# Cross products of one tile on ScalarE and GpSimd, W2's permutation over two phases, four q buffers

## The chip, the cores and the metric

The program runs on one NeuronCore of one Trainium2 chip. Its engines work beside each other, each in the order of its own instruction list, and wait for one another by semaphores: TensorE (PE in the profile, its weight loads PEld), VectorE (DVE), ScalarE (ACT), GpSimd (POOL) and SyncE (SP), which here only issues DMAs. The metric is the time of one execution on the device in microseconds (us). The kernel before takes 627.04 us, the median of three runs.

## What is computed

The reference, cut to what matters (B=4 blocks of S=512 rows, D=512, H=2048):

```python
x = x + xattn(_layernorm(x), ctx_2048)      # block by block
x = x + ffn(_layernorm(x), W1, W2, W3)

def xattn(x, weight):                        # weight is the context
    xq = quant_dequant_act_1x128(x)          # fp8 e4m3 grid, one scale per row and 128 columns
    wq = quant_dequant_weight_128x128(weight)  # one scale per 128x128 block
    return jnp.einsum('emk,enk->emn', xq, wq)

def ffn(x, W1, W2, W3):
    hidden = jax.nn.silu(x @ W1.T) * (x @ W3.T)
    hidden = fwht(hidden)                    # Walsh-Hadamard transform over H, / sqrt(H)
    return hidden @ W2.T
```

## The kernel before

**Tiles.** A block b (0 to 3) has TI=4 row tiles i of 128 rows; D is cut into KC=4 pieces, H into HC=16. All four blocks go one after the other through the same stages, with W1, W2 and W3 held in SBUF.

**Cross product.** Context rows and normalised x rows are put on the fp8 grid in units u=0..7 (0 to 3 context tiles, 4 to 7 x tiles). A unit is three VectorE instructions (`quantise`, L702, L705, L708, into `zb`/`mb`; an x unit has `x_max` L735 and `x_scales` L685 to L691 ahead of it) and two on GpSimd (`round_tile`, L636 and L640, into one of two `qb` buffers), then a DMA transpose from SyncE's queue (`turn_q`) into `qt_ctx` or `qt_x`. `product(b, g)` (L369) multiplies for row tile g // 4 and piece g % 4 into one of two `ps_x` banks; `add_product` (L765) takes it off with four VectorE instructions (256 of them are in the whole program), scaled by `coef`, which `block_scales` (L752) makes from all x scales of the block. A product must wait until the product two before it has been added. After a tile's four products come `y_stats`, `root_z` on GpSimd, `z_offset`, `high_z` on ScalarE, `low_z` (L787) and the DMA transpose `turn_z`.

**Gate phase** of a block: for j=0..15 twelve matmuls for the gate (`ps_g`) and twelve for the linear part (`ps_u`), both L376; `silu` on ScalarE (L548), `hidden` on VectorE (L818), `high_h` on ScalarE (L555), `hidden_low` on VectorE (L825). TensorE is two steps ahead at most.

**Down phase**: for each row tile i, 16 pieces c of three matmuls (L420), then `store(b, i)` on VectorE (L867). Tile i waits for the store of tile i - 2. In the first one piece c also waits for `low_w2(c)`.

**What is done for the next block.** In the gate phases of blocks 1 and 2 VectorE prepares the next block (context units at j=1, 2, x units at j=4 to 7, `block_scales` at j=8), and from j=`G_FROM`=8 TensorE puts two products behind each j. For block 1 this is done in block 0's gate phase, and its 16 products stand in block 0's down phase (`FIRST_DOWN_PRODUCTS`).

**The weights, once.** At the start W2 is transposed (`turn_w2`), multiplied by the Hadamard matrix (`mix_w2`, L347), copied out by ScalarE (`stage_w2`, `store_w2`), written to DRAM and read back in another order (`write_mixed`, `read_mixed`), multiplied once more (`fold_w2`, L357) and copied into place (`place_w2`, L486). W1 and W3 come in through a ring, two steps ahead of their use in block 0's gate phase: `norm_w13`, `scales_w13`, `high_w13` (L502), `low_w13` (L810), a DMA transpose. W2's final scales need peaks over all partitions: `weight_peaks` on VectorE (L845), one all-reduce on GpSimd (`gpeaks`, L669), `weight_scales` on VectorE, and after them the sixteen pairs `high_w2` (ScalarE, L540) and `low_w2` (VectorE, L830).

**Order.** It is written out by hand: each engine's block of the program lists its helpers in turn, with the numbers j, t and c in the conditions as places.

## Time and profile before

| what | us |
|---|---|
| median of 3 runs (lowest, highest) | 627.04 (626.31, 629.36) |
| the profiled execution, timed as a whole | 625.52 |
| its span in the profile | 623.7 |
| TensorE busy | 570.9 (92% of the span) |
| VectorE busy | 366.6 (59%) |
| ScalarE busy | 203.1 (33%) |
| GpSimd busy | 109.6 (18%) |

The span is the time from the first to the last instruction of the profile, and 1.8 us lie around it. A line of a timeline gives start, duration, engine, source line, operation and, in brackets, the idle time ahead of it and what ended it.

### The profile page before, as it was taken

Reading aid. Unit: us, or ns where it says so; the run is one execution under the profiler, and the core shown is the slowest. Engines: PE = TensorE matmul, PEld = TensorE weight load, DVE = VectorE, ACT = ScalarE, POOL = GpSimd, SP = SyncE. Lnnn points to the kernel's source line nnn. Section 1 sums busy time; section 2 is a strip of 40 time slices with the busy share of each in tenths; the row PEclk is TensorE's granted clock in tenths of the full one; section 3 lists DMA queues with packets and bytes.
Section 4 is the critical chain, followed back from the end, with each engine's and each line's share of the span. In section 5 each row is a group of like instructions: output and inputs, shape, how many; then the busy total and the mean of one; then the engine's idle time right before and its main releaser. Section 6 shows DMA issues by size and latency. Waiting matters only on the chain.

```text
span 623.7 us, 7010 instructions
## 1 busy us (share of the span) xinstructions
PE 570.9 (92%) x2498; PEld 253.6 (41%) x2498; DVE 366.6 (59%) x846; ACT 203.1 (33%) x346; POOL 109.6 (18%) x93
## 2 busy tenths in 40 slices
PE   3796499997779999998999999979999999999997
PEld 1442134443323444433444444434444444444443
DVE  6796838998969938787674048787741022222100
ACT  1864568786453211332222011322240022222000
POOL 2561100333400105450000016430000000000000
PEclk9998779998989999998999999989999999999999
DMA  8998769887710241030004021010012000000000
GB/s 297 305 285 267 185 169 197 189 180 152 193 19 18 52 117 35 17 94 8 1 1 85 35 84 35 8 26 1 1 34 68 34 2 1 0 1 0 18 17 35
DMA packets 91074, 50.92 MB, mean 82 GB/s; under 512 B 69792, under 2 KB 78240, under 8 KB 90528
## 3 DMA queue, kind: packets, MB, share of 16 engines
q1 hardware_dynamic: 82208, 42.09, 27.5%
q10 hardware_dynamic: 8832, 8.39, 4.5%
q8 instruction: 20, 0.33, 0.2%
q14 instruction: 14, 0.11, 0.1%
HBM read 25.30 MB, written 8.39 MB: 54 GB/s over the span
## 4 chain that ended last, share of the span: by engine, by line
PE 52%; DVE 13%; issue 4%; ACT 2%; POOL 0%; ACTq 0%; DVEq 0%
PE ps_d L420 25%; PE ps_u L376 14%; PE ps_g L376 12%; DVE zb L702 2%; DVE hid L818 2%; DVE mb L705 2%; PE ps_x L369 1%; DVE x_sb L765 1%; ACT h_hi L555 1%; ACT zb L512 1%; DVE xamax L735 1%; DVE bn L718 1%; DVE h_lo L825 1%; DVE w2s L830 1%; DVE xsafe L685 0%
## 5 line engine op out<-in xcount | busy, mean ns | idle before, releaser
L376 PE MATMUL ps_g<-zt,w 128*128 128x512 f16 x768 | 179.9, 385 | 8.8 <-DMA w<-wn 7.9
L376 PE MATMUL ps_u<-zt,w 128*128 128x512 f16 x768 | 179.0, 383 | 0.4 <-DVE hid L818 0.4
L420 PE MATMUL ps_d<-w2s,h_hi 128*128 128x512 f16 x512 | 153.5, 381 | 4.5 <-DVE w2s L830 4.1
L376 PEld LDWEIGHTS ps_g<-zt,w 128*128 128x128 f16 x768 | 75.5, 99 | 104.9 <-DMA w<-wn 10.9
L376 PEld LDWEIGHTS ps_u<-zt,w 128*128 128x128 f16 x768 | 75.5, 99 | 94.3 <-issue 4.1
L420 PE MATMUL ps_d<-w2s,h_lo 128*128 128x512 f16 x256 | 97.8, 382 | 0.0
L555 ACT CAST h_hi<-hid 128x512 f16<-128x512 f32 x64 | 39.5, 617 | 174.6 <-DVE hid L818 174.6
L818 DVE SCALAR_TENSOR_TENSOR hid<-hid,hid_sc,ps_u 128x512 f32<-128x512 f32 x64 | 47.6, 744 | 76.1 <-PE ps_u L376 76.0
L548 ACT ACTIVATE hid<-ps_g,silu_sc 128x512 f32<-128x512 f32 x64 | 43.5, 679 | 108.8 <-PE ps_g L376 108.8
L420 PEld LDWEIGHTS ps_d<-w2s,h_hi 128*128 128x128 f16 x512 | 49.6, 98 | 67.6 <-issue 9.6
L765 DVE SCALAR_TENSOR_TENSOR x_sb<-ps_x,coef,x_sb 128x128 f32<-128x128 f32 x256 | 70.0, 343 | 3.1 <-PE ps_x L369 2.8
L825 DVE TENSOR_TENSOR h_lo<-hid,h_hi 128x512 f16<-128x512 f32 x64 | 48.3, 754 | 37.6 <-ACT h_hi L555 37.6
L867 DVE SCALAR_TENSOR_TENSOR x_sb<-ps_d,outmul,x_sb 128x512 f32<-128x512 f32 x16 | 12.0, 749 | 89.0 <-PE ps_d L420 89.0
L636 POOL TENSOR_TENSOR zb<-zb,mb 128x512 f32<-128x512 f32 x28 | 38.8, 1386 | 119.5 <-DVE mb L708 119.4
L640 POOL TENSOR_TENSOR qb<-zb,mb 128x512 f16<-128x512 f32 x28 | 41.6, 1486 | 7.5 <-DMA qt_ctx<-qb 3.4
L420 PEld LDWEIGHTS ps_d<-w2s,h_lo 128*128 128x128 f16 x256 | 25.1, 98 | 30.5 <-issue 0.6
L369 PE MATMUL ps_x<-qt_ctx,qt_x 128*128 128x512 f16 x64 | 25.5, 398 | 12.7 <-DVE x_sb L765 12.7
L648 POOL TENSOR_TENSOR rs<-ve,half 128x1 f32<-128x1 f32 x16 | 11.1, 696 | 143.9 <-DVE ve L776 143.9
L810 DVE SCALAR_TENSOR_TENSOR wn<-ring,sc,wn 128x512 f16<-128x512 f32 x32 | 27.6, 903 | 6.4 <-ACT wn L502 6.4
L524 ACT ACTIVATE zb<-x_sb,nm,rs 128x512 f32<-128x512 f32 x16 | 13.0, 810 | 43.5 <-DVE nm L781 36.4
L347 PE MATMUL ps_g<-h_lo,had 128*128 128x512 f32 x32 | 19.3, 686 | 3.9 <-ACT h_lo L462 3.9
L502 ACT ACTIVATE wn<-ring,sc 128x512 f16<-128x512 f32 x32 | 21.3, 714 | 1.7 <-DVE sc L791 0.9
(88 smaller groups left out, 360.2 us busy)
## 6 DMA issues: line engine op xcount, KB each, us to landing
ring<-in_L_ffn_W_dram SPq DMA_DIRECT2D x32, 256.0 KB, 3.2
ctx_sb<-in_ctx_dram SPq DMA_DIRECT2D x16, 256.0 KB, 4.0
x_sb<-in_x_dram SPq DMA_DIRECT2D x16, 256.0 KB, 3.5
w<-in_L_ffn_W_dram SPq DMA_DIRECT2D x16, 256.0 KB, 7.4
w_mixed_dram<-h_hi ACTq DMA_DIRECT2D x4, 1024.0 KB, 8.5
out_dram<-x_sb SPq DMA_DIRECT2D x16, 256.0 KB, 2.0
h_lo<-w_mixed_dram ACTq DMA_DIRECT2D x2, 1024.0 KB, 5.6
x_sb<-w_mixed_dram ACTq DMA_DIRECT2D x2, 1024.0 KB, 5.8
```

What stands on the lines that cost most here:

```text
L369: nc.tensor.matmul(ps_x[:, n % 2, :], qt_x[:, kb, i * P:(i + 1) * P], qt_ctx[:, kb, :], start=True, stop=True).then_inc(g_ready, 1)
L376: last = nc.tensor.matmul(bank, w13[:, w, wt, j * P:(j + 1) * P], zt[:, z, :], start=n == 0, stop=n == 3 * KC - 1)
L420: last = nc.tensor.matmul(ps_d[:, i % 2, :], ht[:, at:at + P], cols(w2s_f16, (2 * c + s) * D, D), start=n == 0, stop=n == 3 * HC - 1)
L502: nc.scalar.mul(wn[:, slot(j, w), 0:D], ring[:, slot(j, w), :], cols(sc13, j * 2 + w, 1)).then_inc(w13_hi_done, 1)
L548: nc.scalar.activation(hid[:, j % 2, :], ps_g[:, j % 2, :], ACT.Silu, scale=cols(silu_sc, j, 1)).then_inc(silu_done, 1)
L555: nc.scalar.copy(cols(h_hi, j * S, S), hid[:, j % 2, :]).then_inc(hhi_done, 1)
L636: nc.gpsimd.tensor_tensor(v, v, mb[:, k, :], ALU.add).then_inc(pool_step, 1)
L640: nc.gpsimd.tensor_tensor(qb[:, k, :], v, mb[:, k, :], ALU.subtract).then_inc(q_done, 1)
L765: last = nc.vector.scalar_tensor_tensor(out=y, in0=ps_x[:, n % 2, nb * P:(nb + 1) * P], scalar=cols(coef, g * TI + nb, 1), in1=y, op0=ALU. ...
L810: nc.vector.scalar_tensor_tensor(out=wn[:, s, D:2 * D], in0=ring[:, s, :], scalar=cols(sc13, j * 2 + w, 1), in1=wn[:, s, 0:D], op0=ALU.mul ...
L818: nc.vector.scalar_tensor_tensor(out=hid[:, k, :], in0=hid[:, k, :], scalar=cols(hid_sc, j, 1), in1=ps_u[:, k, :], op0=ALU.mult, op1=ALU.m ...
L825: nc.vector.tensor_tensor(cols(h_lo, j * S, S), hid[:, j % 2, :], cols(h_hi, j * S, S), ALU.subtract).then_inc(hlo_done, 1)
```

## The change

Five edits go together.

1. **Side tile.** In blocks 0 and 1 the four products of row tile 2 (`SIDE`) go into `ps_g` (`side_product`). ScalarE scales each with four instructions of 128x128 into `mb` (`scale_side`), and GpSimd adds it to x (`add_side`). VectorE has 12 products to add there, not 16.
2. **W2's permutation.** The folds 0 to 7 stay ahead of the first gate phase, 8 to 15 stand in it, two in each of j=0..3, in `ps_x`. The DMAs and copies of that half move too; `norm_w13(0)`, `norm_w13(1)`, `high_w13(0)` and `normalise_x(0, ..)` stand at other t, `had2` behind two x units, loads of W2 between the first `turn_q`.
3. **Block 1's units.** Context units go from j=5..8 to j=4..7, x statistics to j=8, 9, the first two x units to j=11, 12, and the last two behind the last `low_w2`, followed there by `block_scales`. `weight_peaks` goes from j=13 to j=12, `weight_scales` from j=14 to j=13, ahead of `hidden(0, 13)`; on GpSimd the all-reduce stands after unit 5 instead of unit 7.
4. **Later blocks.** `G_FROM` is 10: twelve products stand in the gate phases of blocks 1 and 2, four in the down phases, behind c=1, 4, 7, 10 of tile 0.
5. **Buffers.** `qb` has four buffers.

The core of the diff:

```diff
-    FIRST_DOWN_PRODUCTS = {0: (13, 15), 1: (0, 2, 4, 6, 8, 10, 12, 14), 2: (0, 2, 4, 6, 8, 10)}
-    G_FROM = 8
+    SIDE = 2
+    FIRST_DOWN_MAIN = ((13, 15), (0, 2, 4, 6, 8, 10), (0, 2, 4, 6), ())
+    FIRST_DOWN_SIDE = ((), (5, 9, 12, 15), (), ())
+    DOWN_MAIN = ((1, 4, 7, 10), (), (), ())
+    G_FROM = 10
...
-        qb = sb("qb", [P, 2, D], F16)
+        qb = sb("qb", [P, 4, D], F16)
...
+            def side_product(b, kb):
+                if kb == 0:
+                    quantised_ready(b, SIDE)
+                if kb < 2:
+                    if b == 0:
+                        pe.wait_ge(w2_stored, HC)
+                    else:
+                        pe.wait_ge(silu_done, b * HC)
+                else:
+                    pe.wait_ge(side_scaled, b * KC + kb - 1)
+                nc.tensor.matmul(ps_g[:, kb % 2, :], qt_x[:, kb, SIDE * P:(SIDE + 1) * P], qt_ctx[:, kb, :],
+                                 start=True, stop=True).then_inc(side_ready, 1)
...
+            def scale_side(b, kb):
+                n = b * KC + kb
+                act.wait_ge(side_ready, n + 1)
+                if kb < 2:
+                    act.wait_ge(q_done, (b + 1) * NQ)
+                else:
+                    act.wait_ge(side_added, n - 1)
+                for nb in range(TI):
+                    last = nc.scalar.mul(mb[:, kb % 2, nb * P:(nb + 1) * P], ps_g[:, kb % 2, nb * P:(nb + 1) * P],
+                                         cols(coef, (SIDE * KC + kb) * TI + nb, 1))
+                last.then_inc(side_scaled, 1)
...
+                    if b == 0 and j < 4:
+                        fold_w2(8 + 2 * j)
...
+                if t == 3:
                     for i in range(TI):
                         normalise_x(0, i)
-                if t in (7, 11, 15):
-                    read_mixed((t - 7) // 4)
-                if t == 9:
+                if t in (7, 11):
+                    norm_w13((t - 7) // 4, junk_first)
+                if t == 10:
+                    read_mixed(0)
+                if t == 13:
                     high_w13(0)
```

**On VectorE, from block 0's last j to block 1's first product.** Ahead of the change (`w2s` is `low_w2`, `x_sb<-ps_x` is `add_product`, `x_sb<-ps_d` is `store(0, 0)`):

```order
L825 TENSOR_TENSOR h_lo<-hid,h_hi 128x512 [waits hhi_done]
L830 SCALAR_TENSOR_TENSOR w2s<-w2s,rowmul 128x512 [waits w2_hi_done] x10
L765 SCALAR_TENSOR_TENSOR x_sb<-ps_x,coef,x_sb 128x128 [waits g_half_used,g_ready]
L765 SCALAR_TENSOR_TENSOR x_sb<-ps_x,coef,x_sb 128x128
L765 SCALAR_TENSOR_TENSOR x_sb<-ps_x,coef,x_sb 128x128 [waits g_used]
L765 SCALAR_TENSOR_TENSOR x_sb<-ps_x,coef,x_sb 128x128
L867 SCALAR_TENSOR_TENSOR x_sb<-ps_d,outmul,x_sb 128x512 [waits down_ready]
```

and with the change (the rows left out between the two parts are the same unit once more):

```order
L933 SCALAR_TENSOR_TENSOR w2s<-w2s,rowmul 128x512 [waits w2_hi_done] x8
L835 TENSOR_REDUCE xamax<-zb 128x4 [waits zn_done]
L785 TENSOR_SCALAR xsafe<-xamax 128x4 [waits dve_step]
L787 RECIPROCAL xinv<-xsafe 128x4 [waits dve_step]
L788 TENSOR_SCALAR sx<-xsafe 128x4
L791 TENSOR_SCALAR xinv<-xinv 128x4 [waits dve_step]
L802 TENSOR_TENSOR zb<-zb,xinv 128x512 [waits q_done,dve_step]
L805 TENSOR_SCALAR mb<-zb 128x512 [waits dve_step]
L808 TENSOR_SCALAR mb<-mb 128x512 [waits dve_step]
```

```order
L852 TENSOR_TENSOR coef<-sx,sw 128x64
L968 SCALAR_TENSOR_TENSOR x_sb<-ps_d,outmul,x_sb 128x512 [waits down_ready,dve_step]
L865 SCALAR_TENSOR_TENSOR x_sb<-ps_x,coef,x_sb 128x128 [waits g_half_used,g_ready]
L865 SCALAR_TENSOR_TENSOR x_sb<-ps_x,coef,x_sb 128x128
L865 SCALAR_TENSOR_TENSOR x_sb<-ps_x,coef,x_sb 128x128 [waits g_used]
```

Two x units, the scales and a store now stand between the last `low_w2` and the first added product.

**On TensorE, the end of block 0's first down tile and the start of its second**, with the change (the row that waits for `w2_staged` begins tile 1; the third product row is product 2 of block 1):

```order
L470 MATMUL ps_d<-w2s,h_hi 128x512 [waits w2_lo_done,hlo_done]
L470 MATMUL ps_d<-w2s,h_hi 128x512
L470 MATMUL ps_d<-w2s,h_lo 128x512
L398 MATMUL ps_x<-qt_ctx,qt_x 128x512 [waits w2_placed,g_used]
L470 MATMUL ps_d<-w2s,h_hi 128x512 [waits w2_staged]
L470 MATMUL ps_d<-w2s,h_hi 128x512
L470 MATMUL ps_d<-w2s,h_lo 128x512
L398 MATMUL ps_x<-qt_ctx,qt_x 128x512 [waits g_used]
L470 MATMUL ps_d<-w2s,h_hi 128x512 x2
```

The products stand at the places where they stood; the two rows of products wait for `g_used`, which `add_product` counts.

**On GpSimd, around the all-reduce of the peaks.** Ahead of the change it follows unit 7:

```order
L636 TENSOR_TENSOR zb<-zb,mb 128x512 [waits v_done]
L640 TENSOR_TENSOR qb<-zb,mb 128x512 [waits pool_step,q_in1]
L669 ISA
L669 ISA gpeaks<-peaks 128x2 [waits peaks_done]
```

and with the change it stands between the units 5 and 6:

```order
L719 TENSOR_TENSOR qb<-zb,mb 128x512 [waits pool_step,q_in1]
L760 ISA
L760 ISA gpeaks<-peaks 128x2 [waits peaks_done]
L715 ISA
L715 TENSOR_TENSOR zb<-zb,mb 128x512 [waits v_done]
L719 TENSOR_TENSOR qb<-zb,mb 128x512 [waits pool_step,q_in2]
```

An instruction without operands (ISA) stands ahead of the all-reduce, and a second one now stands behind it, ahead of the next unit.

## Rows read from the trace of the kernel before

**Rows 1.** Page, busy time, share of the span and instructions of an engine.
```profile
PE 570.9 (92%) x2498; PEld 253.6 (41%) x2498; DVE 366.6 (59%) x846; ACT 203.1 (33%) x346; POOL 109.6 (18%) x93
```

**Rows 2.** Windows by phase: length, busy us by engine, granted clock, DMA share, GB/s.
```profile
80.84:176.62 95.78, 87.82 (x384) 37.82 (x384) 78.86 (x175) 63.74 (x122) 24.42 (x18) 0.96 0.79 176
180.05:228.97 48.92, 47.55 (x208) 19.88 (x209) 40.47 (x109) 16.68 (x25) 3.77 (x5) 0.97 0.16 39
228.97:321.13 92.16, 88.49 (x401) 39.31 (x400) 68.31 (x159) 22.37 (x35) 26.25 (x20) 0.98 0.14 38
321.13:362.57 41.44, 41.44 (x193) 18.78 (x192) 11.39 (x24) 6.47 (x9) 0.94 (x2) 1.00 0.22 45
362.57:454.40 91.83, 88.19 (x401) 39.21 (x400) 68.20 (x159) 22.38 (x35) 26.16 (x20) 0.98 0.10 26
...
495.90:578.80 82.90, 82.90 (x386) 37.61 (x385) 22.34 (x31) 20.26 (x31) 0.00 (x0) 1.00 0.01 4
```

**Rows 3.** TensorE's timeline in block 1's gate phase, j=9, at product 2.
```profile
282.80 0.61 PE L369 MATMUL ps_x<-qt_ctx,qt_x 128*128 128x512 f16 x1 [3.43 <-DVE x_sb L765]
283.20 4.21 PE L376 MATMUL ps_u<-zt,w 128*128 128x512 f16 x12
```

**Rows 4.** VectorE's timeline at the start: x peaks, unit 5, products, last low part.
```profile
26.30 1.39 DVE L735 TENSOR_REDUCE xamax<-hid 128x4 f32<-128x512 f32 x2 [2.79 <-ACT hid L512]
...
31.68 1.68 DVE L702 TENSOR_TENSOR hid<-hid,xinv 128x512 f32<-128x512 f32 x1
...
44.05 2.36 DVE L765 SCALAR_TENSOR_TENSOR x_sb<-ps_x,coef,x_sb 128x128 f32<-128x128 f32 x8
...
76.54 0.69 DVE L787 TENSOR_TENSOR hid<-zb,hid 128x512 f16<-128x512 f32 x1 [1.19 <-ACT hid L526]
```

**Rows 5.** TensorE's timeline: two folds, and the first gate matmuls.
```profile
34.13 1.02 PE L357 MATMUL ps_u<-h_lo,had 128*128 128x512 f32 x2
34.99 0.60 PE L339 MATMUL ps_d<-eye,w 128*128 128x128 f32 x4
...
80.84 4.66 PE L376 MATMUL ps_g<-zt,w 128*128 128x512 f16 x12 [0.87 <-ACT w2s L486]
```

**Rows 6.** VectorE's timeline in block 0's gate phase: hidden 5, 6, then unit 4, unit 7's end.
```profile
115.16 0.74 DVE L818 SCALAR_TENSOR_TENSOR hid<-hid,hid_sc,ps_u 128x512 f32<-128x512 f32 x1
...
121.32 0.74 DVE L818 SCALAR_TENSOR_TENSOR hid<-hid,hid_sc,ps_u 128x512 f32<-128x512 f32 x1
...
142.43 0.68 DVE L735 TENSOR_REDUCE xamax<-zb 128x4 f32<-128x512 f32 x1
...
145.34 2.42 DVE L810 SCALAR_TENSOR_TENSOR wn<-ring,sc,wn 128x512 f16<-128x512 f32 x2
...
166.99 0.43 DVE L708 TENSOR_SCALAR mb<-mb 128x512 f32<-128x512 f32 x1
```

**Rows 7.** GpSimd's timeline: unit 7's second instruction and the all-reduce of the peaks.
```profile
169.68 1.38 POOL L640 TENSOR_TENSOR qb<-zb,mb 128x512 f16<-128x512 f32 x1 [0.48 <-POOL zb L636]
177.15 0.37 POOL L669 PARTITION_ALL_REDUCE gpeaks<-peaks  x1 [6.09 <-issue]
```

**Rows 8.** VectorE's timeline from the peaks to block 1's first product.
```profile
171.41 0.17 DVE L845 TENSOR_REDUCE peaks<-rowmul 128x1 f32<-128x16 f32 x1
...
191.99 1.42 DVE L830 SCALAR_TENSOR_TENSOR w2s<-w2s,rowmul 128x512 f16<-128x512 f32 x2 [0.18 <-ACT w2s L540]
193.33 1.12 DVE L765 SCALAR_TENSOR_TENSOR x_sb<-ps_x,coef,x_sb 128x128 f32<-128x128 f32 x4
```

**Rows 9.** VectorE's timeline in the down phases of blocks 1 and 2: last statistics, first store.
```profile
325.32 0.15 DVE L776 TENSOR_SCALAR ve<-mv 128x1 f32<-128x1 f32 x1
...
338.78 0.74 DVE L867 SCALAR_TENSOR_TENSOR x_sb<-ps_d,outmul,x_sb 128x512 f32<-128x512 f32 x1
...
468.28 0.74 DVE L867 SCALAR_TENSOR_TENSOR x_sb<-ps_d,outmul,x_sb 128x512 f32<-128x512 f32 x1
```

**Rows 10.** TensorE's timeline: a wait without a slow stretch behind it.
```profile
165.14 2.76 PE L376 MATMUL ps_g<-zt,w 128*128 128x512 f16 x12 [3.25 <-DMA w<-wn]
```

More of the change, by code:

```diff
@@ L213, in slot, with main_tiles, main_before, main_number @@
             return (2 * j + w) % 4
+        def main_tiles(b):
+            return [i for i in range(TI) if b >= 2 or i != SIDE]
+        def main_before(b):
+            return sum(len(main_tiles(a)) for a in range(b)) * KC
+        def main_number(b, i, kb):
+            return main_before(b) + main_tiles(b).index(i) * KC + kb
         def nth(n):
@@ L903, in _ @@
             x_unit(0, 1)
-            low_w13(0)
+            nc.vector.tensor_reduce(same[:], eye32[:].rearrange("p (c f) -> p f c", f=8), AX_X,
+                                    ALU.add).then_inc(dve_step, 1)
+            dve.wait_ge(dve_step, step.next())
+            nc.vector.tensor_tensor(had2[:].rearrange("p (c f) -> p c f", f=8),
+                                    same[:].unsqueeze(1).broadcast_to([P, HC, 8]),
+                                    had[:].rearrange("p (c f) -> p c f", f=8)[:, :, 0:1].broadcast_to([P, HC, 8]),
+                                    ALU.mult).then_inc(had2_done, 1)
             x_unit(0, 2)
@@ L953, in _ @@
                     low_w2(5)
-                hidden_low(0, j)
-                if 9 <= j < 13:
-                    x_max(1, j - 9)
-                    x_scales(j - 9, 1)
-                    x_unit(1, j - 9)
+                    low_w2(6)
+                hidden(0, j)
+                if j + 3 < HC:
+                    scales_w13(j + 3)
+                if j == 12:
+                    weight_peaks()
                 if j == 14:
                     low_w2(2)
+                if j == 15:
+                    low_w2(7)
+                hidden_low(0, j)
+                if 11 <= j < 13:
+                    x_max(1, j - 11)
+                    x_scales(j - 11, 1)
+                    x_unit(1, j - 11)
+                if j == 14:
                     low_w2(3)
-            for c in range(6, HC):
+                    low_w2(4)
+            for c in range(8, HC):
                 low_w2(c)
+            for i in (2, 3):
+                x_max(1, i)
+                x_scales(i, 1)
+                x_unit(1, i)
+            block_scales()
+            store(0, 0)
             for g in range(4):
                 add_product(1, g)
-                if g == 0:
-                    store(0, 0)
             y_stats(1, 0)
@@ L975, in _ @@
             low_z(1, 0)
+            store(0, 1)
             for g in range(8, 12):
@@ L978, in _ @@
                 if g == 9:
-                    store(0, 1)
                     z_offset(1, 1)
             y_stats(1, 2)
+            y_stats(1, 3)
             low_z(1, 1)
-            for g in range(12, NG):
-                add_product(1, g)
-                if g == 13:
-                    z_offset(1, 2)
-            y_stats(1, 3)
+            z_offset(1, 2)
+            z_offset(1, 3)
             low_z(1, 2)
-            z_offset(1, 3)
             low_z(1, 3)
@@ L1027, in _ @@
                 if after:
+                    for g in range(2 * (HC - G_FROM), NG):
+                        add_product(b + 1, g)
+                    y_stats(b + 1, 3)
                     for i in range(TI):
```

304 lines of the change are left out of this document (178 added, 126 removed).

## The prediction

> **What bounds the kernel now.** I read the page's busy line first: TensorE is busy 570.9 of 623.7 us [rows 1], so only some 53 us of it are idle, and any gain is idle time taken away. The windows by phase say where it lies. Block 3's gate phase takes 82.90 us for 384 matmuls, 5.18 a step j, 0.216 a matmul; an undisturbed down phase takes 41.44, 10.36 a tile [rows 2]. Against these, the gate phases of blocks 1 and 2 take 92.16 and 91.83, block 0's 95.78 and its down phase 48.92 [rows 2]. What is ahead of 80.84 us is the start. So I look at four places: the start, block 0, the two middle gate phases, and their down phases.
>
> In the middle gate phases the timeline shows TensorE at j=9 waiting 3.43 us in front of its third product, which needs the first one to be taken off by VectorE, and VectorE is still making the last x units and `coef`. The twelve matmuls behind it take 4.21 us, not 2.76, so a part of them ran slow [rows 3, 10]. In block 0 the chain is VectorE's: it falls behind TensorE from the first context unit on (6.16 us from one `hidden` to the next against 5.18 [rows 2, 6]), and the end of the phase hangs on the peaks: units, all-reduce, scales, sixteen low parts [rows 7, 8].
>
> **Middle gate phases (gain).** With `G_FROM` 10 VectorE has two steps with nothing but `hidden` work before the first product, so the wait of 3.43 and the slow stretch of 1.45 go, and four products less stand there. 16 x 5.18 + 12 x 0.216 = 85.5; 0.6 for small waits gives 86.1. That is -6.1 and -5.7 [rows 2]. The four products come back in the down phases, 4 x 0.216 = 0.9 each. Sum for both blocks: -10.1 (bounds -9 to -10.8). What could be late next at j=10 is `coef`: it stands at j=8, two steps ahead, and is covered.
>
> **Middle down phases (a new wait).** VectorE must add products 12 to 15 and make the last statistics before it turns to the z chain and to `store(b, 0)`, for which tile 2 waits. The last product stands behind c=10: 33 matmuls and 3 products, 7.8 us into the phase; it is added at 9.3 and its statistics are done at 10.3. Before they were done 4.3 us into the phase (325.47 against 321.13), and the store ended at 339.52, 14.0 us later [rows 9]. The chain between is unchanged, so it now ends 24.3 us into block 1's down phase. Tile 2 wants it at 2 x 10.36 + 0.9 = 21.6: a stall of 2.7. In block 2 there are no context peaks ahead of the store and it came 14.6 us into the phase [rows 2, 9]; 6 later is 20.6, under 21.6: no stall. The clock after a wait of this length: after 3.43 us one stretch ran slow (+1.45) [rows 3], after 3.25 us another did not (2.76 for twelve) [rows 10]. I take 0.8. So +3.5, bounds +1.2 (transposes landing as early as in block 2) and +4.2.
>
> **Start.** Before, the x peaks begin at 26.30 after a wait of 2.79 for ScalarE's normalised x; products begin at 44.05; the last low z ends at 77.23 and the gate phase begins 3.6 later [rows 4, 5]. Now x is normalised some 6 us earlier, but `norm_w13(0)` stands behind stage 7, and VectorE's `scales_w13(0)` waits for it ahead of the x peaks. Stepping ScalarE's copies through t=3 to 7 (0.5 each, four normalisations, one DMA issue) puts it at 28.7, so the peaks begin at 29.2: +2.9. With `had2` moved in behind them (1.5) products begin near 48.4, not 44.05. From there 12 products at 1.1 (2.36 for two) [rows 4], four statistics at 1.05, four low z at 0.65, `low_w13(1)` and small ones come to 22 us; the last `high_z` waits for the transpose of tile 1, 4 more. The last low z ends at 74.6 and the gate phase begins at 78.2: -2.6, bounds -5 and +1. The side tile is cheap in this: `scale_side` has no row; four 128x128 instructions of ScalarE lie between one and four whole 128x512 ones, 0.5 to 2.4 us. I take 1.0, near the short end, as they move a quarter each. GpSimd's add is priced by its 128x512 add, 1.3 to 1.7. Both run beside VectorE's tile 1, so either end moves the start by under 1.
>
> **Block 0's gate phase.** Eight folds stand in j=0..3, two matmuls and 0.86 each [rows 5], 6.9 us on TensorE. With the slow first stretch (4.66 against 2.76: 1.9) `hidden(4)` comes at 78.2 + 1.9 + 5 x 5.18 + 6.9 = 112.9. From here VectorE leads. Three steps with a context unit at 6.16 [rows 6] bring `hidden(7)` at 131.4. Steps 7 to 10 hold the x statistics and add 6.4, 5.3 and 3.5 (VectorE is behind, so a step costs its own work or ScalarE's, whose 2048-wide square stands in j=8 and 10). Step 10 costs 6.8 (square and normalisation hold up `high_h`), step 11 with the first x unit 8.6, and from `hidden(12)` to the end of unit 5 it is 6.1, `weight_peaks` in it. The end of unit 5 is at 168.1. Before, unit 7 ended at 167.4 [rows 6]. So the two units that are taken out are eaten by the folds and by the statistics.
>
> **The peaks.** Before, unit 7's end at 167.4 is followed by GpSimd's two instructions until 171.06, 6.09 us of "issue", and the all-reduce until 177.52, though the peaks were ready at 171.59 [rows 7, 8]. GpSimd, not VectorE, sets this time, counted from its last ordinary instruction. Having the peaks 7 us earlier is worth nothing while unit 5 is ahead of the all-reduce: 168.1 + 3.6 + 6.1 + 0.4 = 178.2, +0.7. The Trainium skill, GPSIMD Engine Reference, section 2.1, says that the first call of a freshly loaded kernel pays about 6 us with no instruction to be seen; the trace agrees with 6.09. If it were a wait for the peaks instead, the all-reduce would come 6 us sooner and the whole time be 626.
>
> From the all-reduce to the last `low_w2` it was 15.9 us (177.52 to 193.41) [rows 7, 8]. Now `hidden(13)` with its cast and low part also stands behind the scales (1.9), and two normalisations stand among ScalarE's high parts (0.7): 18.5, so the last `low_w2` ends at 196.8, +3.4 (bounds 0 and +7).
>
> **Block 0's down phase (the largest cost).** Before, VectorE's first `add_product` begins at 193.33, with the last low part's end [rows 8]. Now two x units of 2.91 (142.43 to 145.34) [rows 6], `coef`, `store(0, 0)` 0.75 and the product 1.1 stand there, and the second unit shares its time with GpSimd's rounding of the first (one of a unit's passes, L702, took 1.68 beside GpSimd, of a whole unit's 2.91 without it) [rows 4, 6]: 5.8 + 1.0 + 0.4 + 0.7 + 1.1 = 9.0. TensorE meets product 2 after the last piece of tile 0 and the first of tile 1, 1.5 us after that low part, and product 2 needs product 0 to be added. It waits 7.5 (bounds 6.4, without any sharing, and 9.5), and the next matmuls are slow, 1.5 (1.45 there) [rows 3]. Rule against it: the Trainium skill, SBUF — State Buffer, section "SBUF: two separate sides", has the pair of ports locked for a whole instruction of whichever engine came first. Unit 3's three passes would then each wait for up to 1.3 us, 3 more than I took for sharing, less what GpSimd is done with; the time would be 634.
>
> The rest of the phase is what it was, so the phase ends 3.4 + 7.5 + 1.5 = 12.4 later, less 0.6 of waits that it held before: +11.8, at 240.8. Block 1's last z tile I put at 239.7 (product 11 near 225, then statistics, `z_offset`, two high z with a transpose between); it is hidden by 1 us.
>
> **Sum.** +11.8 (block 0, the start's -2.6 and the folds in it) - 10.1 + 3.5 = +5.2. On the profiled execution: 623.7 + 5.2 = 628.9 span, 630.7 with the 1.8 around it. The median of the runs is 627.04, 1.5 above this execution, so I predict 632.2.
>
> **Rivals.**
> (1) No change: VectorE is less behind in block 0's gate phase than I step out. If unit 5 ends 4 to 5 us sooner, at 163.5, the sum is +0.6: 627.6. For it: VectorE is busy only 78.9 of 95.8 us there [rows 2], and two units are gone. Against it: the steps that I priced are rows of this phase.
> (2) Faster: VectorE keeps up with TensorE altogether. Then `hidden(12)` comes with TensorE's step 12, at 154.3, and unit 5 ends at 160.4: 7.7 sooner, and with a down stall of 1.2: 622.2. It decides from block 0 costing under 3.5 us. The same side would be reached if the wait in front of product 2 did not come, that is if the change didn't order what its rows say (-9: 623).
> (3) Slower by more: the start is not earlier (+2.6), units share to the full (+2), block 1's z is late (+1): 638.
>
> **How the numbers follow.** Forecast 0.50, rival 1 0.22, rival 2 0.16, rival 3 0.12. About 0.5% (3.1 us) is what a measurement of this kernel can tell from no change. The forecast's own spread, from the bounds, is 628.5 to 636; a tenth of it lies within 0.5%, some of rival 1 above it. The range goes from inside rival 2 to rival 3: 624.5 to 638.5. Faster 0.15, same 0.25, slower 0.60.
>
> **What would show it.** In the profile after: a TensorE wait of 6.4 to 9.5 us on VectorE's `x_sb` in front of a product early in block 0's down phase; the all-reduce 6 us behind GpSimd's last instruction, near 178; gate phases of blocks 1 and 2 of 86 us; a wait of 1 to 3 us at tile 2 of block 1's down phase and none in block 2's; block 0's gate phase from about 78. The prediction is wrong if block 1's gate phase begins before 235, or if the middle gate phases keep their wait.

## The result, and the profile after

| | before | changed |
|---|---|---|
| median (runs) | 626.67 us (623.77 to 629.36, 4 runs) | 636.25 us (633.74 to 638.52, 4 runs) |
| profiled execution / its span | 625.52 / 623.7 | 635.29 / 633.5 |

The ratio is 1.0153, 95% interval 1.0091 to 1.0214: slower by 1.5%. The forecast was +5.2 us on the span and 632.2 in all; measured are +9.8 on the span and 636.25. The direction, the places and most of the prices hold; what was short is block 0's down phase and the start, as the experiments show.

Windows by phase of the changed kernel, as in [rows 2]: length, busy us (and count) of PE, PEld, DVE, ACT and POOL, granted clock, DMA share, GB/s. They are block 0's gate and down phase, then blocks 1 and 2 in the same way, and block 3's gate phase:
```profile
79.76:187.69 107.93, 95.95 (x400) 41.49 (x401) 73.11 (x168) 68.36 (x131) 18.48 (x15) 0.94 0.74 172
187.69:247.09 59.40, 48.96 (x210) 20.41 (x209) 41.65 (x107) 20.20 (x39) 13.08 (x13) 0.91 0.15 36
247.09:333.31 86.22, 86.03 (x397) 38.41 (x396) 62.93 (x140) 22.29 (x35) 25.61 (x19) 1.00 0.16 40
333.31:377.17 43.86, 42.48 (x198) 19.10 (x197) 16.58 (x43) 6.47 (x9) 1.50 (x3) 1.00 0.18 43
377.17:463.38 86.21, 86.03 (x398) 38.37 (x396) 62.92 (x140) 22.28 (x35) 25.61 (x19) 1.00 0.11 28
463.38:505.68 42.30, 42.30 (x197) 19.20 (x196) 14.30 (x39) 6.47 (x9) 1.10 (x2) 1.00 0.18 44
505.68:588.56 82.88, 82.88 (x385) 37.56 (x384) 22.35 (x31) 20.28 (x31) 0.00 (x0) 1.00 0.01 4
```
The middle gate phases are 86.2 us long instead of 92.16 and 91.83, and TensorE has 0.2 us of gap left in them. Everything before 247.09 is where the time went: block 1's gate phase began at 228.97 before [rows 2], 18.1 us sooner. From there to the end it is 386.4 us (633.5 - 247.09) against 394.7: a gain of 8.3.

TensorE's timeline, the places of its waits (start, length, engine, line, operation, idle time ahead and what ended it):
```profile
79.76 5.28 PE L418 MATMUL ps_g<-zt,w 128*128 128x512 f16 x12 [14.54 <-DMA zt<-hid]
...
209.15 0.61 PE L398 MATMUL ps_x<-qt_ctx,qt_x 128*128 128x512 f16 x1 [7.60 <-DVE x_sb L865]
209.54 1.06 PE L470 MATMUL ps_d<-w2s,h_hi 128*128 128x512 f16 x2
...
229.16 0.39 PE L398 MATMUL ps_x<-qt_ctx,qt_x 128*128 128x512 f16 x1 [1.39 <-DVE x_sb L865]
...
356.44 0.60 PE L470 MATMUL ps_d<-w2s,h_hi 128*128 128x512 f16 x2 [1.38 <-DVE x_sb L968]
```
The wait of 7.60 stands in front of product 2, as forecast. Two matmuls take 1.06 us right behind it and 0.59 from 215.31 on. The 15 matmuls between take 6.16 us, not 3.24, so the slow stretch costs 2.9; the granted clock was 0.52 from 209.15 to 215.31 and 1.00 from there to 222.00. The wait at 229.16 was not forecast.

VectorE's timeline: `scales_w13(0)`, the x peaks, the last low z of block 0; then `hidden(4)`, the peaks of the weights, the first of the scales, the last low part; two small steps of x unit 3; `z_offset(1, 0)`:
```profile
30.48 0.17 DVE L900 TENSOR_SCALAR tb<-sq 128x2 int32<-128x2 int32 x1 [6.83 <-ACT zt L556]
30.89 1.27 DVE L835 TENSOR_REDUCE xamax<-hid 128x4 f32<-128x512 f32 x2
74.54 0.69 DVE L890 TENSOR_TENSOR hid<-zb,hid 128x512 f16<-128x512 f32 x1 [0.71 <-ACT hid L588]
115.64 0.74 DVE L921 SCALAR_TENSOR_TENSOR hid<-hid,hid_sc,ps_u 128x512 f32<-128x512 f32 x1
167.26 0.17 DVE L946 TENSOR_REDUCE peaks<-rowmul 128x1 f32<-128x16 f32 x1
180.78 0.15 DVE L950 TENSOR_SCALAR gs<-gpeaks 128x1 int32<-128x1 int32 x1 [7.50 <-POOL gpeaks L760]
198.98 0.75 DVE L933 SCALAR_TENSOR_TENSOR w2s<-w2s,rowmul 128x512 f16<-128x512 f32 x1 [0.57 <-ACT w2s L602]
203.28 0.75 DVE L785 TENSOR_SCALAR xsafe<-xamax 128x4 f32<-128x4 f32 x1
204.34 1.11 DVE L791 TENSOR_SCALAR xinv<-xinv 128x4 f32<-128x4 f32 x1
222.69 0.21 DVE L884 TENSOR_SCALAR nm<-mv,rs 128x1 f32<-128x1 f32 x1 [4.33 <-POOL rs L743]
```
GpSimd's timeline: the end of unit 5's rounding, the all-reduce of the peaks, the two instructions of unit 2's rounding, and the root for `z_offset(1, 0)`:
```profile
172.88 1.53 POOL L719 TENSOR_TENSOR qb<-zb,mb 128x512 f16<-128x512 f32 x1
180.38 0.37 POOL L760 PARTITION_ALL_REDUCE gpeaks<-peaks  x1 [5.97 <-issue]
202.75 1.26 POOL L715 TENSOR_TENSOR zb<-zb,mb 128x512 f32<-128x512 f32 x1 [22.00 <-DVE mb L808]
204.15 1.27 POOL L719 TENSOR_TENSOR qb<-zb,mb 128x512 f16<-128x512 f32 x1
222.05 0.60 POOL L743 TENSOR_TENSOR rs<-ve,half 128x1 f32<-128x1 f32 x1
```
The all-reduce again comes 6 us behind GpSimd's last ordinary instruction (6.09 in [rows 7], 5.97 here), though the peaks were there 13.0 us earlier, at 167.43.

### The profile page after: what moved, and what is told of

The parts are those of the page before. It is cut to its first block, busy times and chain, and to the rows that moved or that the text cites. A ratio compares the mean times of both kernels' runs of the same rounds, so it can differ in the third digit from the quotient of the medians.

```text
span 633.5 us, 7030 instructions
## 1 busy us (share of the span) xinstructions
PE 568.7 (90%) x2498; PEld 253.8 (40%) x2498; DVE 357.8 (56%) x814; ACT 211.9 (33%) x378; POOL 118.1 (19%) x101
## 4 chain that ended last, share of the span: by engine, by line
PE 61%; DVE 20%; ACT 6%; issue 6%; DMA 4%; POOL 2%; SPq 1%; ACTq 0%; DVEq 0%; POOLq 0%
PE ps_d L470 22%; PE ps_u L418 17%; PE ps_g L418 17%; DVE mb L805 2%; DVE zb L802 2%; DVE hid L921 2%; DVE h_lo L928 2%; DMA zt<-hid 2%; DVE wn L913 2%; PE ps_x L398 1%; DVE x_sb L865 1%; ACT h_hi L617 1%; PE ps_g L370 1%; DMA w<-in_L_ffn_W_dram 1%; PE ps_x L381 1%
## 5 line engine op out<-in xcount | busy, mean ns | idle before, releaser
L470 PE MATMUL ps_d<-w2s,h_hi 128*128 128x512 f16 x512 | 154.2, 383 | 2.8 <-DVE x_sb L968 1.4
L865 DVE SCALAR_TENSOR_TENSOR x_sb<-ps_x,coef,x_sb 128x128 f32<-128x128 f32 x224 | 61.0, 343 | 4.1 <-PE ps_x L398 4.1
L398 PE MATMUL ps_x<-qt_ctx,qt_x 128*128 128x512 f16 x56 | 22.2, 397 | 14.6 <-DVE x_sb L865 14.6
L913 DVE SCALAR_TENSOR_TENSOR wn<-ring,sc,wn 128x512 f16<-128x512 f32 x32 | 25.6, 840 | 1.7 <-ACT wn L564 1.7
L370 PE MATMUL ps_g<-h_lo,had 128*128 128x512 f32 x32 | 20.6, 735 | 5.7 <-ACT h_lo L512 5.6
L890 DVE TENSOR_TENSOR hid<-zb,hid 128x512 f16<-128x512 f32 x16 | 11.0, 690 | 19.2 <-ACT hid L588 19.2
```

What stands on the lines that cost most here:

```text
L370: nc.tensor.matmul(ps_g[:, t % 2, :], had[:], stage[t % 2], start=True, stop=True).then_inc(w2_mixed, 1)
L398: nc.tensor.matmul(ps_x[:, n % 2, :], qt_x[:, kb, i * P:(i + 1) * P], qt_ctx[:, kb, :], start=True, stop=True).then_inc(g_ready, 1)
L470: last = nc.tensor.matmul(ps_d[:, i % 2, :], ht[:, at:at + P], cols(w2s_f16, (2 * c + s) * D, D), start=n == 0, stop=n == 3 * HC - 1)
L865: last = nc.vector.scalar_tensor_tensor(out=y, in0=ps_x[:, n % 2, nb * P:(nb + 1) * P], scalar=cols(coef, (i * KC + kb) * TI + nb, 1), in1 ...
L913: nc.vector.scalar_tensor_tensor(out=wn[:, s, D:2 * D], in0=ring[:, s, :], scalar=cols(sc13, j * 2 + w, 1), in1=wn[:, s, 0:D], op0=ALU.mul ...
```

## The experiments

Because a kernel's start turned out to vary, each profile is read in two parts: when block 0's gate phase begins, and the time from block 0's first `hidden` to block 1's first `hidden`, called **stretch** below. The changed kernel was profiled twice, and its two stretches are 0.7 us apart, so differences of that size say nothing. Ratios are to the kernel before, on the same chip.

| kernel | gate phase begins | stretch | median us | ratio (95%) |
|---|---|---|---|---|
| before | 80.84 | 146.3 | 626.7 | 1 |
| changed | 79.76 | 163.7 | 636.3 | 1.0153 (1.0091 to 1.0214) |
| changed_again | 86.07 | 164.4 | 638.0 | 1.0179 (1.0130 to 1.0228) |
| middle_only | 80.96 | 146.5 | 620.4 | 0.9893 (0.9853 to 0.9933) |
| fill_the_wait | 82.91 | 157.7 | 628.7 | 1.0018 (0.9993 to 1.0044) |
| root_first | 86.29 | 163.1 | 636.7 | 1.0142 (1.0105 to 1.0178) |
| scales_later | not read | not read | 632.0 | 1.0054 (1.0028 to 1.0080) |
| reads_later | 82.76 | 166.2 | 637.5 | 1.0163 (1.0128 to 1.0197) |
| peaks_early | 83.75 | 159.8 | 631.0 | 1.0052 (1.0016 to 1.0087) |
| products_later | 87.11 | 154.2 | 629.0 | 1.0011 (0.9978 to 1.0044) |
| narrow_folds | 79.98 | 158.5 | 633.3 | 1.0098 (1.0061 to 1.0134) |
| thin_read | 78.94 | 162.6 | 633.4 | 1.0107 (1.0047 to 1.0167) |
| thin_traffic | 76.90 | 164.0 | 631.8 | 1.0026 (0.9988 to 1.0064) |
| three_together | 77.00 | 148.9 | 616.8 | 0.9837 (0.9791 to 0.9883) |

### The middle edit alone

The kernel before, with this:

```diff
-    G_FROM = 8
+    DOWN_MAIN = (1, 4, 7, 10)
+    G_FROM = 10
...
+                    for g in range(2 * (HC - G_FROM), NG):
+                        add_product(b + 1, g)
+                    y_stats(b + 1, 3)
```


> The kernel before with the middle blocks' edit alone: G_FROM 10, and products 12 to 15 of blocks 2 and 3 behind c = 1, 4, 7, 10 of the first down tile. Theory A (the phases of a program that are not touched keep their times, and the middle phases lose what they lose in the changed kernel, where everything behind block 1's gate phase is 8.3 us shorter): a time 8.3 below the kernel before, 618.4 where that takes 626.7 (ratio 0.987). The prediction's own terms (-10.1 for the gate phases, +3.5 for the down phases) give -6.6, 620.1. Theory B (the middle gain of the changed kernel leans on its four qb buffers, because with two the rounding still waits for transposes): the wait of some 3 us in front of the third product at j = 10 stays in part, and the gain is under 5, above 621.7. Block 0 must begin its down phase and block 1 its gate phase (228.97) as in the kernel before.

Measured: 620.36 against 628.17, -7.8; the profiled span is 616.1, -7.6. Block 0 is as before (stretch 146.5), and there is one wait of 1.37 us at tile 2 of block 1's down phase. The gain does not need four qb buffers: theory A. This edit is worth 7 to 8 us (1.1% by the ratio, 7.6 by the profile); the rest of the change costs 2.6% (1.0153 - 0.9893), some 16.

### The wait for the all-reduce filled

```diff
+                if j == 12:
+                    for i in (2, 3):
+                        x_max(1, i)
+                        x_scales(i, 1)
+                        x_unit(1, i)
+                    block_scales()
...
-            for i in (2, 3):
-                x_max(1, i)
-                x_scales(i, 1)
-                x_unit(1, i)
-            block_scales()
```


> The changed kernel with VectorE's x units 2 and 3 of block 1 and coef moved from behind the low parts of W2 to step 12 of the gate phase, behind unit 1, where VectorE then waits 7.50 us for the all-reduce's gpeaks; ScalarE's two normalisations stand at j = 12 and 13. Theory A (GpSimd's last rounding before the all-reduce sets the end of the peaks, so those 7.50 us are free): gpeaks still near 180.4, the last low part still within 1 us of 199.7, VectorE's wait 1 to 2 us instead of 7.5, TensorE's 7.60 in front of product 2 shrinks to under 2 and the slow stretch behind it goes: block 1's gate phase begins 7 to 9 us sooner than 247.1 and the time is 627 to 629. Theory B (it is VectorE's work that sets the low parts, the wait is only its shadow): the two units of 2.9 us push the low parts back by 5 us or more, product 2 waits as little but TensorE waits for the low parts in tile 0 instead, and the time stays at 634 or more.

Two rows of VectorE and TensorE in its trace, the first of the weight scales and product 2:
```profile
184.58 0.15 DVE L946 TENSOR_SCALAR gs<-gpeaks 128x1 int32<-128x1 int32 x1 [0.27 <-POOL gpeaks L756]
...
208.14 0.39 PE L398 MATMUL ps_x<-qt_ctx,qt_x 128*128 128x512 f16 x1 [1.02 <-DVE x_sb L861]
```
VectorE's wait is 0.27 instead of 7.50, TensorE's 1.02 instead of 7.60, nothing runs slow behind it, and the stretch is 6.0 shorter. Mostly theory A, with a part of B: the last low part comes 114.4 us after the first `hidden` (205.31 - 90.94), not 110.9, and TensorE waits 11.25 us ahead of gate step 15, because `low_w13(15)` stands behind the moved units on VectorE; in the changed kernel it waits 2.55 and 5.06 us around that step. The units are cheaper where VectorE waited anyway, but not free there.

### The root ahead of the side tile

```diff
             def side_and_roots(b):
+                if b:
+                    root_z(b, 0)
                 for kb in range(KC):
                     add_side(b, kb)
-                    if kb == 1:
+                    if kb == 1 and not b:
                         root_z(b, 0)
```


> The changed kernel with GpSimd's root_z(1, 0) ahead of the side tile's two adds, behind which it stood. Theory A (VectorE's wait of 4.33 us at 222.69 for rs2, and TensorE's 1.39 at 229.16 that follows from it, come from that place in GpSimd's order): both go, block 1's gate phase begins 1.4 to 2.5 us sooner than 247.1 and the time falls by as much, to 634 to 635. Theory B (tile 1's high and low parts have other waits behind, so that the wait only moves): VectorE's wait is gone, TensorE's time is unchanged within 0.5 us.

Theory B, nearly whole. VectorE's wait for the root is gone, one of 3.99 us for ScalarE's high z stands there instead, TensorE's 1.39 is unchanged, and the ratio (1.0142) can't be told from the changed kernel's. ScalarE makes the first high z only behind its four `scale_side`, so the side tile holds it up in another place.

### The scales of W1 and W3 later

```diff
-            scales_w13(0)
             for i in range(TI):
                 x_max(0, i)
...
             block_scales()
+            scales_w13(0)
```


> The changed kernel with VectorE's scales_w13(0) moved from ahead of block 0's x peaks to behind its first x unit and coef. Theory A (its wait of 6.83 us for ScalarE's squares holds up the whole start): the x peaks begin at 24 to 26 instead of 30.89, the gate phase of block 0 4 to 6 us sooner than at 79.76, and as VectorE's steps follow one another from there to the down phase, the time falls by 4 to 6, to 630 to 632. Theory B (the start is as long as ScalarE's copies and the way of W2's permutation to memory and back): the peaks come early and the products wait for the folds instead; the gate phase begins less than 1.5 us sooner and the time falls by less than 1.5.

The time is theory A's: -1.0% against 1.0153, some 6 us. Its mechanism is not shown: the execution that was profiled took 637.36 us against a median of 632.00, so nothing is read from its trace. In `three_together`, which has the same edit, the x peaks begin at 23.69 instead of 30.89, but the first product is added at 47.43 instead of 49.69: of the 7.2 us that VectorE wins, 2.3 are left at the products, which is nearer theory B.

### The read of W2 later, and the same kernel once more

```diff
-            read_mixed(2)
             high_z(0, 1)
...
             high_z(0, 3)
+            read_mixed(2)
             read_mixed(3)
```


> The changed kernel with ScalarE's read_mixed(2), the 1 MB of W2 that comes back permuted, moved from ahead of block 0's second high z to behind its last, next to read_mixed(3). In the profiles of the changed kernel and of three variants of it, block 0's gate phase began at 79.76, 86.29, 82.91 and 83.02, and a z transpose took up to 9.9, 16.2, 14.9 and 6.2 us from its issue to landing (3.3 in the middle), while this read took 9.6, 17.4 and 14.8. Theory A (the z transposes share the DMA engines with that read, and are held up by it): each lands in under 7 us, the last low z ends by 74, the gate phase begins at 77 to 79, folds 8 to 11 have their data in time, and the time falls by 2 to 5, to 631 to 634, on a day when the kernel before takes 627 to 628. Theory B (they are held up by the write of W2's last quarter or by the loads of W1 and W3, issued before them): the transposes take as long as before, the folds in step 0 wait for the read on top of it, and the time is the same or longer by 1 to 3.

The longest z transpose took 7.8 us, but it was now the last ones that shared with two reads. The gate phase began at 82.76, 7.9 us after the last low z had ended at 74.86, and the ratio is the changed kernel's: theory B. Moving the traffic inside the same window bought nothing. The stretch is 2.5 us longer, and no run says why.

> The changed kernel itself once more, beside the others. Theory A (its first profile, with the first gate phase at 79.76, caught a good start; the start of this kernel lies between 79.8 and 87.1 from one execution to the next, by how long the z transposes take): the gate phase of block 0 begins after 81, and the runs spread over 5 us or more, with a ratio of 1.010 to 1.020. Theory B (79.8 is what the kernel does, and the variants moved it): it begins within 0.7 us of 79.76 again and the ratio is 1.013 to 1.018.

Theory A. The start of the changed kernel, first as it was first profiled, then again; each time TensorE's first gate matmuls, and the time of block 0's four z transposes from issue to landing (shortest, middle, longest):
```profile
79.76 5.28 PE L418 MATMUL ps_g<-zt,w 128*128 128x512 f16 x12 [14.54 <-DMA zt<-hid]
DMA to landing us min/median/max: 3.6/4.7/9.9
```
```profile
86.07 4.43 PE L418 MATMUL ps_g<-zt,w 128*128 128x512 f16 x10 [21.70 <-DMA zt<-hid]
DMA to landing us min/median/max: 4.1/7.9/17.4
```
Seven profiles have this start's code unaltered (changed, changed_again, fill_the_wait, root_first, peaks_early, products_later, narrow_folds). They begin the gate phase at 79.76, 86.07, 82.91, 86.29, 83.75, 87.11 and 79.98: 83.7 on average. The two with the start of before begin it at 80.84 and 80.96.

### Less of W2's traffic

The edit of `thin_read`; `thin_traffic` also writes 256 of 2048 rows of the last quarter and reads 16 of its 128 partitions:

```diff
-                nc.scalar.dma_start(y2[dc], mixed_dram[dc].rearrange("(q l) d -> q (l d)", l=HC)).then_inc(
+                m = 256 if dc == 2 else 2048
+                nc.scalar.dma_start(y2[dc][:, 0:m], mixed_dram[dc].rearrange("(q l) d -> q (l d)", l=HC)[:, 0:m]).then_inc(
```


> The changed kernel with read_mixed(2) bringing back 256 of its 2048 columns, an eighth of its 1 MB; the rest is left out, so three of folds 8 to 11 work on old data. In the changed kernel and six variants with this read where it is, z transposes of block 0 took up to 9.9, 16.2, 14.9, 6.2, 14.7, 17.9 and 8.9 us to land, and the first gate phase began at 79.8 to 87.1. Theory A (this read, next to the write of W2's last quarter, is what holds up the z transposes): they land in 3 to 5 us each, the gate phase begins at 76 to 78.5 and the time falls by 3 to 6, to a ratio of 1.003 to 1.009 against the kernel before. Theory B (the write is, or the loads and transposes of W1 and W3): the longest still takes over 8 us, the gate phase begins after 79.5, and the ratio stays above 1.011.

Half of each: the longest transpose took 6.5 us, the gate phase began at 78.94, and the ratio of 1.0107 has an interval that holds both. So the write was thinned too:

> The changed kernel with three of W2's transfers thinned: the write of its last quarter stores 256 of 2048 rows, and the reads of the last two quarters bring back an eighth each; the rest is left out. With the read of the third quarter alone thinned, the longest z transpose of block 0 took 6.5 us and the first gate phase began at 78.94, against 17.4 and 86.07, and 9.9 and 79.76, in two profiles of the changed kernel. Theory A (the way of W2 to memory and back is all that holds the z transposes up): each lands in under 4.5 us, the four in under 12 from the first one's issue to the last one's, the gate phase begins before 77.5, the runs spread over less than 4 us, and the ratio against the kernel before is 1.000 to 1.007. Theory B (the rest comes from the loads and transposes of W1 and W3, or from the chain of high z, transpose and buffer itself): 78 to 80 as with the one read thinned, and a ratio of 1.007 to 1.014.

The same two rows of `thin_traffic`:
```profile
76.90 5.21 PE L418 MATMUL ps_g<-zt,w 128*128 128x512 f16 x12 [12.26 <-DMA zt<-hid]
DMA to landing us min/median/max: 3.1/3.2/4.7
```
Theory A in what it costs. Two of its bounds were missed: the longest transpose took 4.7 us, not 4.5, and from the first one's issue (61.01) to the gate phase it was 15.9 us, not 12, since each of the last two still waits for its high z and that for its buffer. The gate phase began 6.8 us ahead of the average of seven, ten runs lie within 3.3 us (629.35 to 632.65), and the ratio falls from 1.015 or 1.018 to 1.0026. That ratio is less sure than its interval says: the kernel before spread over 12 us in this comparison (622.15 to 634.23), the two medians (631.77 and 628.80) give 1.0047, and without its three longest runs the kernel before has a median of 627.15, which gives 1.0074, just on theory B's side. So the traffic is worth 5 to 10 us of the time, and the trace shows the mechanism better than the runs show its size. The stretch behind is unchanged (164.0). W2's permutation by memory, 1 MB out and 1 MB back beside the z transposes, is what makes this start late and uneven. `thin_traffic` still writes and reads an eighth.

### The all-reduce earlier

```diff
             round_tile(1, TI)
-            round_tile(1, TI + 1)
             pool.wait_ge(peaks_done, 1)
             nc.gpsimd.partition_all_reduce(gpeaks[:], peaks[:], P, RMAX).then_inc(gpeaks_done, 1)
-            for u in range(TI + 2, NQ):
+            for u in range(TI + 1, NQ):
```


> The changed kernel with GpSimd's all-reduce of the weight peaks one unit earlier in its order: behind the rounding of x unit 0 of block 1 and ahead of that of unit 1. Unit 0's rounding ends at 166.5 and VectorE's peaks are there at 167.4 in the changed kernel's profile. Theory A (the all-reduce comes 6.0 us after GpSimd's last ordinary instruction, whether or not the peaks are there): gpeaks at 172.5 to 173, VectorE's wait of 7.50 is gone, the last low part ends 6 to 7 us sooner than 199.7, TensorE's wait in front of product 2 stays near 7.5, block 1's gate phase begins 6 to 7 sooner than 247.1 and the time is near 630. Theory B (the 6 us are paid from when the peaks arrive): gpeaks at 173.5 or later. Theory C (block 0's low parts are held by VectorE's and ScalarE's work, not by gpeaks): gpeaks at 173 but the last low part less than 3 us sooner, and the time above 633.

GpSimd's rounding of unit 0, the all-reduce and the start of unit 1's rounding, in its trace:
```profile
170.43 1.53 POOL L719 TENSOR_TENSOR qb<-zb,mb 128x512 f16<-128x512 f32 x1
178.23 0.37 POOL L759 PARTITION_ALL_REDUCE gpeaks<-peaks  x1 [6.27 <-issue]
185.90 1.26 POOL L715 TENSOR_TENSOR zb<-zb,mb 128x512 f32<-128x512 f32 x1 [7.29 <-issue]
```
and two rows of VectorE, its wait for `gpeaks` and four low parts of W2:
```profile
178.63 0.15 DVE L949 TENSOR_SCALAR gs<-gpeaks 128x1 int32<-128x1 int32 x1 [0.92 <-POOL gpeaks L759]
185.17 4.88 DVE L932 SCALAR_TENSOR_TENSOR w2s<-w2s,rowmul 128x512 f16<-128x512 f32 x4
```
The peaks were there at 172.87, 5.36 us ahead, and the last instruction had ended at 171.96, 6.27 ahead. With [rows 7, 8] (5.57 and 6.09) that says that the time runs from the last instruction and not from the peaks: theory A for GpSimd. VectorE waits 0.92 for `gpeaks` instead of 7.50, and `hidden(13)` comes 5.6 sooner after the first `hidden` (87.3 against 92.9), but the last low part comes 107.0 us after it, only 3.9 sooner, not 6 to 7: a part of theory C. The trace shows where the rest goes. `hidden(12)`, ahead of all that the edit touches, is 1.9 later than in the changed kernel's profile (78.4 against 76.5 after the first `hidden`). And GpSimd begins unit 1's rounding 7.29 us behind the all-reduce, though VectorE had finished that unit at 176.40, so the rounding (185.90 to 188.84) now runs beside VectorE's low parts, and four of them take 4.88 us, where four took 3.0 in the changed kernel. Stretch -3.9, ratio -1.0%.

### The products later

```diff
-    FIRST_DOWN_MAIN = ((13, 15), (0, 2, 4, 6, 8, 10), (0, 2, 4, 6), ())
-    FIRST_DOWN_SIDE = ((), (5, 9, 12, 15), (), ())
+    FIRST_DOWN_MAIN = ((13, 15), (11, 12, 14, 15), (1, 3, 5, 8, 11, 14), ())
+    FIRST_DOWN_SIDE = ((), (12, 14), (0, 2), ())
```


> The changed kernel with block 1's products moved back in TensorE's order of the first down phase: product 2 behind c = 11 of tile 1 instead of c = 0, the four side products behind c = 12 and 14 of tile 1 and c = 0 and 2 of tile 2, the last six in tile 2. Theory A (the wait of 7.60 us in front of product 2 and the slow stretch behind it, some 2.3 us, are pure loss on TensorE): they go, TensorE ends its down phase some 9 us sooner, and the time falls by 7 to 10, to 627 to 630. Theory B (TensorE's wait is the shadow of VectorE's chain: block 1's last low z ended at 240.5 in the changed kernel, its transpose lands 3.3 later, 3 us ahead of the gate phase): the wait goes, but the gate phase then waits for the z transposes, begins near 243 to 244, and the time falls by 3 to 4, to 633 to 634.

TensorE's product 2, and block 1's first gate matmuls:
```profile
216.09 0.39 PE L398 MATMUL ps_x<-qt_ctx,qt_x 128*128 128x512 f16 x1 [0.49 <-DVE x_sb L865]
...
244.25 2.75 PE L418 MATMUL ps_g<-zt,w 128*128 128x512 f16 x12 [1.48 <-issue]
```
Theory A: the wait is 0.49, nothing behind it is slow, the wait at 229.16 has no counterpart, and the stretch is 9.5 us shorter. B's mechanism is seen at its start only: the gate phase waits 1.48 us. VectorE's chain had not been the bound that I took it for: with the products placed later its wait of 4.33 for the root is 0.22, and the last low z comes 6.1 sooner, counted from the first `hidden` (145.5 against 151.6). In the traces this is the largest single step, 9.5 us against 6.0 for `fill_the_wait`, though the ratios of the two (1.0011 and 1.0018) can't be told apart; and it is a table of numbers.

### The folds narrowed

```diff
+                m = 512 if f < 8 else 64
-                bank = (ps_u if f < 8 else ps_x)[:, f % 2, :]
-                nc.tensor.matmul(bank, had2[:], cols(y2[dc], n * 512, 512), start=True, stop=True).then_inc(w2_folded, 1)
+                bank = (ps_u if f < 8 else ps_x)[:, f % 2, 0:m]
+                nc.tensor.matmul(bank, had2[:], cols(y2[dc], n * 512, m), start=True, stop=True).then_inc(w2_folded, 1)
```


> The changed kernel with its folds 8 to 15, those in steps 0 to 3 of the first gate phase, computing 64 of their 512 columns; the other seven eighths of each are left out, and ScalarE still copies whole banks. Eight folds of 0.86 us become eight of 0.1 to 0.2. Theory A (TensorE leads in steps 0 to 3, so each fold is on the path): hidden(4) comes 5 to 6 us sooner after hidden(0), block 1's gate phase too, and the time falls by 5 to 6, to 631 to 632. Theory B (VectorE's and ScalarE's work in steps 4 to 12 takes as long as it takes from step 1 on, and hides the folds): hidden(4) is sooner but hidden(10) is not, and the time falls by under 2.

From `hidden(0)` to `hidden(4)` it is 22.7 us instead of 26.8, to `hidden(10)` 56.1 instead of 60.2, and the stretch is 5.3 shorter: theory A in the trace. What the folds cost, nothing behind them hides. The runs (-0.6%, 3.5 us) give less, within what the uneven start can do.

### Three together

> Three of the variants in one kernel: the changed kernel with block 1's products later in the first down phase, GpSimd's all-reduce of the peaks ahead of unit 1's rounding, and scales_w13(0) behind the x peaks. Against 1.0153 for the changed kernel, the three alone stand at 1.0011, 1.0052 and 1.0054. Theory A (they take away waits at three different places on one chain, so the gains add up, -8.9, -6.3 and -6.2 us): a ratio near 0.981, 616. Theory B (the products and the all-reduce both stand on VectorE's chain to block 1's last low z, which already ends the wait for block 1's gate phase when the products are later; the start is set by the z transposes): the later products are worth all of their own, the other two about half, and the ratio is 0.988 to 0.994, 620 to 624. The kernel before with the middle edit alone stands at 0.9893.

616.84 against 626.79, and 20 us under the changed kernel: between the theories, nearer A. The gate phase begins at 77.00, the last low part comes 105.8 us after the first `hidden`, the stretch is 14.9 shorter than the changed kernel's, and block 1's gate phase begins at 229.25 where it began at 228.97 in the kernel before. It beats both kernels, and the middle edit alone by some 3.5 us, though those two intervals overlap. Most of what it wins over the kernel before is the middle edit (1.1 of 1.6%): its stretch is still 2.6 us longer than before, and its start, 3.8 earlier in this one profile, is the uneven one.

## Why the prediction was right in direction, and short in size

**Middle gate phases** (-10.1): -5.9 and -5.6 by the windows, against -6.1 and -5.7, and the 0.9 for four products came back in each down phase. Together -9.8.

**Middle down phases** (+3.5): the stall at tile 2 of block 1 was 1.38, not 2.7, without a slow stretch, and none came in block 2. The bound of +1.2, with transposes as in block 2, was nearer than the value taken. Together with the gate phases that is -8.3, not -6.6: 1.7 us in the change's favour.

**Start** (-2.6): the step that failed. In the profile it is -1.1, on average of seven profiles +2.8 (83.7 against 80.9). I stepped out VectorE and ScalarE and took "the last `high_z` waits for the transpose of tile 1, 4 more": 3.3 us is the median of a profile's transposes, and the longest of block 0's four took 9.9 and 17.4 in the two profiles. I had not put the moved reads and the write into the window of the z transposes. The trace of before held the sign: its first z transpose, issued at 62.34 beside a read of 1 MB issued at 62.04, took 6.2 us. `thin_traffic` shows what it is worth: the gate phase 6.8 us sooner than the average, and 5 to 10 us of the time.

**Block 0's gate phase**: the 6.9 us of folds came as priced: from `hidden(0)` to `hidden(4)`, with seven of the eight between, it is 26.8 us against 20.7 for four plain steps, 0.87 a fold. `hidden(4)` came at 115.64, not 112.9: 1.6 from the start, the rest from the first twelve matmuls at 5.28 instead of 4.66 and from the first `hidden` behind them. From there to the end of unit 5 (170.96) it is 55.3 us against 55.2. That VectorE would be late although two units were gone was right, and rival 1 fell with it.

**The peaks**: `gpeaks` ended at 180.75 against 178.2, 2.6 late, nearly as much as unit 5 (2.9). GpSimd's last instruction sets it, as the forecast had it and `peaks_early` bears out. The Trainium skill, GPSIMD Engine Reference, section 2.1, puts its 6 us on the first call of a freshly loaded kernel; here an all-reduce of the same kind had run at 101.0 already, and the 6 us came all the same, behind ordinary instructions.

**Down phase** (the largest cost): the last low part was at 199.73 (196.8), the wait 7.60 (7.5). Then 3.4 us more than forecast: the slow stretch cost 2.9, not 1.5; the wait at 229.16 cost 1.39; and the 0.5 that is left is near the 0.6 of old waits that I had taken off. That second wait I had no term for. `root_z(1, 0)` stands on GpSimd behind the side tile's adds, VectorE waits 4.33 for it in the middle of its products. I had named who waits for the products, not who waits for GpSimd's adds. But that place is not the cause of the 1.39: `root_first` takes the 4.33 away and the 1.39 stays, because ScalarE's high z comes behind the side tile's four `scale_side` as well. `products_later` removes both.

**The rule on the ports**: VectorE's unit 3 took 4.44 us (202.57 to 207.01) beside GpSimd's rounding, against 2.91 alone, so +1.5, nearer the 1.0 taken than the 3 more that the rule would have given. What it says is seen, though. Two small steps end with GpSimd's instructions, one at 204.03 and the other at 205.45 beside 204.01 and 205.42, 0.6 and 0.9 longer than in unit 2. The Trainium skill, SBUF — State Buffer, section "SBUF: two separate sides", gives the pair to whoever started first for the whole instruction, and the trace agrees. The price was small because GpSimd had done when the three long passes began.

**Sum**: on the profiles +1.6 (start) +1.3 (to the last low part) +3.4 (down phase) -1.7 (middle and rest) = +4.6, which is 9.8 - 5.2. The medians of two comparisons differ by +9.6 and +11.2. That the miss of 1.7 in the middle phases hid a part of the others is luck. Rival 3 (638) named the right side and a start that is not earlier, for another reason.

## What to carry to other kernels

Ask of a step that is moved which other transfers are in flight where it lands: here 2 MB of traffic that nobody on the engines waited for made four small transposes, for which everybody waited, up to five times as long, in five of seven profiles by far more than in the other two. A second profile of the same kernel is worth more than a third decimal in the first. Where the engine that feeds another is late, look at both ends: three edits of order (the consumer asks later, the producer's wait is shortened, a step that nobody needs yet goes behind) turned 1.5% lost into 1.6% won, with all of the change's work still in it. And take a change of five edits apart first: one of them alone was worth 1.1%, and the other four together cost 2.6%.
